# Recommender forward pass: the second layer's constant moved to tile 1, a tile's rows awaited in two parts, the first layer's first two blocks interleaved

### Which function is being tuned?

```python
emb = emb_tables[jnp.arange(NT)[None, :], categorical_input]
x = jnp.concatenate([emb.reshape(emb.shape[0], -1), numerical_input], axis=1)
h = _bn(jax.nn.relu(x @ w1.T + b1), g1, be1)          # 2353 -> 1024
h = _bn(jax.nn.relu(h @ w2.T + b2), g2, be2)          # 1024 -> 512
h = h @ w3.T + b3                                     # 512 -> 256
xc = x
for i in range(N_CROSS):                              # 3
    s = xc @ cross_alphas[i]
    xc = xc * s[:, None] + cross_bias[i] + xc
z = _bn(jnp.concatenate([xc, h], axis=1), bn_g, bn_b)
return jax.nn.sigmoid(z @ wf.T + bf)
```

### What was edited?

- The categorical indices of tile 0 come by a transfer of their own, and the constants ahead of the other tiles' indices and of `vec`; the index arithmetic waits for them separately.
- The gathers of the first 23 tables and of the last 3 count on two semaphores. The squares are taken in two parts, and a tile's first turn waits for the first part alone.
- In tiles 1 to 15 the first two blocks of the first layer are worked by turns, group by group. Groups 2 to 4 of a tile are turned inside its own first 14 steps, not at the end of the tile before. Other step numbers move with it.
- The second layer's constant: VectorE weighs and adds the eight parts of `w2_raw` in tile 1 (`shift_tmp`), and TensorE adds over the partitions with four matmuls, in place of 32 in tile 2.
- The orders of ScalarE and VectorE follow.

```diff
+    NA = NT - 3
...
-        SUM_H_AT, DOTS_AT, SPREAD_AT, SUM_W2_AT, SUM_2_AT = 18, 19, 95, 60, 40
-        Y_EVEN, Y_ODD, Y_OWN = {34: 2, 56: 3, 72: 4, 98: 5, 122: 6}, {34: 7, 56: 8, 72: 9}, {132: 0, 143: 1}
-        SHIFT2_AT = {60: 0, 70: 1, 80: 2, 90: 3}
-        TURN_AT = {112: 0, 114: 1, 141: 2, 145: 3, 149: 4}
-        SUM_X_AT = 127
+        SUM_H_AT, DOTS_AT, SPREAD_AT, SUM_W2_AT, SUM_2_AT = 27, 33, 116, 60, 40
+        Y_EVEN, Y_ODD, Y_OWN = {50: 2, 62: 3, 84: 4, 98: 5, 114: 6}, {50: 7, 86: 8, 100: 9}, {136: 0, 144: 1}
+        SHIFT2_AT = 110
+        TURN_AT, TURN_OWN = {118: 0, 120: 1}, {1: 2, 5: 3, 13: 4}
+        SUM_X_AT = 133
+        LAYER = [(m, k) for g in ([0, 1], [2], [3], [4]) for m in range(2) for h in g
+                 for k in range(GK * h, min(KT, GK * (h + 1)))]
+        LAYER += [(m, k) for m in range(2, M1) for k in range(KT)]
...
-            sp.dma_start(raw[:, :, :], cat).then_inc(s_raw, 16)
+            sp.dma_start(raw[:, 0:1, :], cat[:, 0:1, :]).then_inc(s_raw[0], 16)
+            sp.dma_start(const_sb[:, :], const).then_inc(s_const, 16)
+            sp.dma_start(raw[:, 1:TILES, :], cat[:, 1:TILES, :]).then_inc(s_raw[1], 16)
             sp.dma_start(vec_sb[:, :], vec).then_inc(s_vec, 16)
-            sp.dma_start(const_sb[:, :], const).then_inc(s_vec, 16)
...
-                    ).then_inc(s_gath[s], 16)
+                    ).then_inc(s_gath[s] if f < NA else s_rest_in[s], 16)
...
-            def sum_squares(t):
+            def sum_squares(t, part):
                 s = t % SLOTS
-                act.wait_ge(s_gath[s], landed(t))
-                act.wait_ge(s_num[s], 16 * (t // SLOTS + 1))
-                twin = (KT - 1) * PT + TWIN
-                nc.scalar.copy(nat[:, s, twin:twin + LAST], nat[:, s, D - LAST:D])
-                nc.scalar.activation(squares[:, :], nat[:, s, 0:D], ACT.Square,
-                                     accum_out=mx_x[:, t % 2:t % 2 + 1]).then_inc(s_askx, 1)
+                f = slice(0, NA * E) if part == 0 else slice(NA * E, D)
+                if part == 0:
+                    act.wait_ge(s_gath[s], landed(t))
+                else:
+                    act.wait_ge(s_rest_in[s], rest_landed(t))
+                    act.wait_ge(s_num[s], 16 * (t // SLOTS + 1))
+                    twin = (KT - 1) * PT + TWIN
+                    nc.scalar.copy(nat[:, s, twin:twin + LAST], nat[:, s, D - LAST:D])
+                nc.scalar.activation(squares[:, f], nat[:, s, f], ACT.Square,
+                                     accum_out=mx_x[:, t % 2, part:part + 1]).then_inc(s_askx, 1)
...
+                link(v.tensor_scalar(shift_tmp, w2_raw[:, 0, :], e1[:, 0:1], None, ALU.mult))
+                for k in range(1, M1):
+                    link(v.scalar_tensor_tensor(out=shift_tmp, in0=w2_raw[:, k, :], scalar=e1[:, k:k + 1], in1=shift_tmp,
+                                                op0=ALU.mult, op1=ALU.add))
+                dve.sem_inc(s_w2e, 1)
...
-                if t == 2 and n in SHIFT2_AT:
-                    m = SHIFT2_AT[n]
-                    pe.wait_ge(s_w2, 16)
-                    last = shift(side[:, SH2:SH2 + M2], w2_raw, e1, M1, [m])
-                    if m == M2 - 1:
-                        last.then_inc(s_shift2, 1)
+                if t == 1 and n == SHIFT2_AT:
+                    pe.wait_ge(s_w2e, 1)
+                    for m in range(M2):
+                        last = mm(side[:, SH2 + m:SH2 + m + 1], shift_tmp[:, m * PT:(m + 1) * PT], ones[:, 0:1],
+                                  start=True, stop=True)
+                    last.then_inc(s_shift2, 1)
...
             for t in range(1, TILES):
-                for m in range(M1):
-
-                    pe.wait_ge(s_h1, M1 * t + m - 1)
-                    for k in range(KT):
-                        if m == 0 and k % GK == 0:
-                            pe.wait_ge(s_lo, GROUPS * t + k // GK + 1)
-                        between(t, KT * m + k)
-                        first(t, m, k, k == 0)
+                for n, (m, k) in enumerate(LAYER):
+                    if k == 0:
+                        pe.wait_ge(s_h1, M1 * t + m - 1 if t > 1 else TB if m == 0 else M1 + m - 1)
+                    if m == 0 and k % GK == 0:
+                        pe.wait_ge(s_lo, GROUPS * t + k // GK + 1)
+                    between(t, n)
+                    first(t, m, k, k == 0)
```

More of the change, by code:

```diff
@@ L33, in wide_cross_mlp @@
     YBLOCKS = -(-KT // YK)
+    NA = NT - 3
+    assert NA * E >= (GROUPS - 1) * GK * PT
     SLOTS = 6
@@ L137, in wide_cross_mlp @@
         mx_w = sb("mx_w", [PT, 1])
-        mx_x, mx_h = sb("mx_x", [PT, 2]), sb("mx_h", [PT, 2])
+        mx_x, mx_h = sb("mx_x", [PT, 2, 2]), sb("mx_h", [PT, 2])
         part2 = sb("part2", [PT, 2])
@@ L159, in wide_cross_mlp @@
         pqt = sb("pqt", [PT, 3, 2])
+        shift_tmp = spread[:, 1, :, :].rearrange("p i r -> p (i r)")[:, 0:L2]
         cc_tmp = squares_sb[:, 0:3 * KT].rearrange("p (i k) -> p i k", i=3)
@@ L226, in wide_cross_mlp @@
         s_vec = sem("s_vec")
-        s_raw = sem("s_raw")
+        s_raw, s_const = [sem(f"s_raw{i}") for i in range(2)], sem("s_const")
         s_w1 = [sem(f"s_w1_{j}") for j in range(-(-KT // SHIFT))]
@@ L234, in wide_cross_mlp @@
         s_pad = sem("s_pad")
-        s_gath = [sem(f"s_gath{s}") for s in range(SLOTS)]
+        s_gath, s_rest_in = [sem(f"s_gath{s}") for s in range(SLOTS)], [sem(f"s_rest_in{s}") for s in range(SLOTS)]
         s_num = [sem(f"s_num{s}") for s in range(SLOTS)]
@@ L253, in wide_cross_mlp @@
         s_h1in = [sem(f"s_h1in{j}") for j in range(N2)]
-        s_shift2, s_shift2r = sem("s_shift2"), sem("s_shift2r")
+        s_w2e, s_shift2, s_shift2r = sem("s_w2e"), sem("s_shift2"), sem("s_shift2r")
         s_2ask, s_2sum, s_h2s = sem("s_2ask"), sem("s_2sum"), sem("s_h2s")
@@ L282, in wide_cross_mlp @@
         STEPS = KT * M1
-        SUM_H_AT, DOTS_AT, SPREAD_AT, SUM_W2_AT, SUM_2_AT = 18, 19, 95, 60, 40
-        Y_EVEN, Y_ODD, Y_OWN = {34: 2, 56: 3, 72: 4, 98: 5, 122: 6}, {34: 7, 56: 8, 72: 9}, {132: 0, 143: 1}
-        SHIFT2_AT = {60: 0, 70: 1, 80: 2, 90: 3}
-        TURN_AT = {112: 0, 114: 1, 141: 2, 145: 3, 149: 4}
-        SUM_X_AT = 127
+        SUM_H_AT, DOTS_AT, SPREAD_AT, SUM_W2_AT, SUM_2_AT = 27, 33, 116, 60, 40
[3 more added lines that the diff above has]
+        SUM_X_AT = 133
         EARLY = M1 - 3
         FIN_AT = 12
+        LAYER = [(m, k) for g in ([0, 1], [2], [3], [4]) for m in range(2) for h in g
+                 for k in range(GK * h, min(KT, GK * (h + 1)))]
+        LAYER += [(m, k) for m in range(2, M1) for k in range(KT)]
+        assert len(LAYER) == STEPS and GROUPS == 5
         def width(g):
@@ L317, in landed, with rest_landed @@
         def landed(t):
-            return 16 * NT * (t // SLOTS + 1)
+            return 16 * NA * (t // SLOTS + 1)
+        def rest_landed(t):
+            return 16 * (NT - NA) * (t // SLOTS + 1)
         @block.sync
         def _(sp):
-            sp.dma_start(raw[:, :, :], cat).then_inc(s_raw, 16)
+            sp.dma_start(raw[:, 0:1, :], cat[:, 0:1, :]).then_inc(s_raw[0], 16)
+            sp.dma_start(const_sb[:, :], const).then_inc(s_const, 16)
+            sp.dma_start(raw[:, 1:TILES, :], cat[:, 1:TILES, :]).then_inc(s_raw[1], 16)
             sp.dma_start(vec_sb[:, :], vec).then_inc(s_vec, 16)
-            sp.dma_start(const_sb[:, :], const).then_inc(s_vec, 16)
             for j in range(-(-KT // SHIFT)):
@@ L336, in spill @@
                 sp.wait_ge(s_gath[s], landed(t))
+                sp.wait_ge(s_rest_in[s], rest_landed(t))
                 sp.wait_ge(s_num[s], 16 * (t // SLOTS + 1))
@@ L526, in _ @@
             nc.scalar.activation(warm[:, :], ones[:, 0:1], ACT.Sqrt)
-            act.wait_ge(s_vec, 32)
+            act.wait_ge(s_vec, 16)
             act.wait_ge(s_w1s, 1)
@@ L530, in _ @@
                 upper_w1(k)
-            sum_squares(0)
+            for part in range(2):
+                sum_squares(0, part)
             for k in range(2, 5):
@@ L537, in _ @@
                 upper_w1(k)
-            relu_h1(0, range(M1))
-            sum_squares(1)
-            for g in range(GROUPS):
+            for part in range(2):
+                sum_squares(1, part)
+            relu_h1(0, range(TB))
+            for g in range(2):
                 upper(1, g)
+            relu_h1(0, range(TB, M1))
             for t in range(1, TILES):
+                for g in range(2, GROUPS):
+                    upper(t, g)
                 sum_squares_h(t - 1)
-                relu_h1(t, [0])
+                relu_h1(t, range(2))
                 upper_h(t - 1)
-                relu_h1(t, [1])
                 if t < TILES - 1:
@@ L556, in _ @@
                 relu_h1(t, [4])
+                if t < TILES - 1:
+                    sum_squares(t + 1, 0)
+                    relu_h1(t, [5])
                 if t % 2:
@@ L561, in _ @@
                 if t < TILES - 1:
-                    sum_squares(t + 1)
```

(77 more changed lines are left out.)

### Where does the old version spend its time?

The page is one execution under the profiler, slowest core; times in us unless marked ns, Lnnn a source line. Parts: engine busy times, 40 slices in busy tenths (PEclk is TensorE's granted clock), DMA queues, the critical chain, the costliest instruction groups (busy, mean ns, idle before and its releaser), DMA issues.

```text
span 699.8 us, 21745 instructions
## 1 busy us (share of the span) xinstructions
PE 632.5 (90%) x9510; PEld 569.2 (81%) x9510; DVE 474.4 (68%) x1378; ACT 301.3 (43%) x484; POOL 428.1 (61%) x439
## 2 busy tenths in 40 slices
PE   0049699997999999999999999999999999999997
PEld 0039699997999999999999899999999995544447
DVE  5879153766574947566586759475675878979884
ACT  0077346233543553464256335534542453543421
POOL 5777777777777777777777777777770000323360
PEclk9999889999999999999999999999999999999996
DMA  8963445443545545353533635455431048475740
GB/s 308 405 166 38 107 69 108 70 106 39 138 68 111 125 55 137 39 139 39 138 42 69 141 39 142 76 103 108 72 39 38 33 159 338 192 277 214 279 164 4
DMA packets 25939, 86.31 MB, mean 123 GB/s; under 512 B 9937, under 2 KB 10356, under 8 KB 21364
## 3 DMA queue, kind: packets, MB, share of 16 engines
q0 software_dynamic: 13312, 19.20, 24.1%
q1 hardware_dynamic: 12532, 65.72, 24.1%
HBM read 59.45 MB, written 25.43 MB: 121 GB/s over the span
## 4 chain that ended last, share of the span: by engine, by line
PE 84%; DVE 7%; POOL 3%; ACT 2%; issue 2%; DMA 1%; SPq 0%; DVEq 0%
PE acc L1179 19%; PE acc L1181 19%; PE acc L1180 19%; PE tp L1210 5%; PE yb L1255 4%; POOL nat L425 3%; PE tp L1179 2%; PE tp L1181 2%; PE tp L1180 2%; DVE xT_sb L738 2%; ACT xT_sb L465 2%; PE side L1218 1%; PE side L1217 1%; PE side L1186 1%; PE tiny L1176 1%
## 5 line engine op out<-in xcount | busy, mean ns | idle before, releaser
L425 POOL DMA_INDIRECT nat<-table,index x416 | 393.9, 947 | 130.8 <-issue 126.2
L1179 PE MATMUL acc<-xT_sb,arena 128*128 128x128 f16 x2304 | 405.3, 220 | 3.6 <-DVE xT_sb L738 3.6
L1180 PE MATMUL acc<-xT_sb,arena 128*128 128x128 f16 x2304 | 405.3, 220 | 0.0
L1181 PE MATMUL acc<-xT_sb,arena 128*128 128x128 f16 x2304 | 405.3, 220 | 0.0
L1179 PEld LDWEIGHTS acc<-xT_sb,arena 128*128 128x128 f16 x2304 | 228.0, 99 | 4.4 <-DVE arena L746 4.4
L1180 PEld LDWEIGHTS acc<-xT_sb,arena 128*128 128x128 f16 x2304 | 226.4, 98 | 1.5
L1181 PEld LDWEIGHTS acc<-xT_sb,arena 128*128 128x128 f16 x2304 | 226.2, 98 | 0.0
L477 ACT ACTIVATE arena<-acc,vec_sb,iv_h 128x128 f32<-128x128 f32 x128 | 57.7, 457 | 182.4 <-PE acc L1267 182.4
L808 DVE SCALAR_TENSOR_TENSOR yb<-spread,vec_sb,yb 128x256 f32<-128x256 f32 x304 | 126.3, 480 | 4.8 <-PE yb L1255 3.2
L433 POOL TENSOR_TENSOR arena<-arena 128x512 f16<-128x512 f32 x16 | 26.9, 1681 | 120.2 <-ACT arena L613 120.2
L465 ACT ACTIVATE xT_sb<-tp,sc_x 128x512 f16<-128x512 f32 (+1 forms) x77 | 49.6, 665 | 84.1 <-DVEq L731 59.6
(11 more groups left out here) (296 smaller groups left out, 856.6 us busy)
## 6 DMA issues: line engine op xcount, KB each, us to landing
x_spill<-nat SPq DMA_DIRECT2D x10, 1176.5 KB, 6.1
arena<-w1t SPq DMA_DIRECT2D x4, 2048.0 KB, 17.6
h_spill<-arena SPq DMA_DIRECT2D x16, 512.0 KB, 3.1
nat<-table,index POOLq DMA_INDIRECT x416
arena<-h_spill SPq DMA_DIRECT2D x3, 2048.0 KB, 7.8
xt_spill<-xT_sb SPq DMA_DIRECT2D x4, 1216.0 KB, 5.8
nat<-xt_spill SPq DMA_DIRECT2D x4, 1216.0 KB, 6.9
w_raw<-x_spill SPq DMA_DIRECT2D x4, 1176.5 KB, 5.6
```

The costliest lines, as they stand in the source:

```text
L425: nc.gpsimd.indirect_dma_start(nat[:, s, f * E:(f + 1) * E], None, table_rows, bass.IndirectOffsetOnAxis(ap=index[:, t, f:f + 1], axis=0), ...
L1179: mm(out, w(0), x(0), start=first, stop=False)
L1180: mm(out, w(0), x(1), start=False, stop=False)
L1181: return mm(out, w(1), x(0), start=False, stop=last)
```

### How fast was the old version?

| | |
|---|---|
| median of 3 runs | 702.49 us (701.81 to 703.09) |
| profiled execution, its own time | 701.63 us |
| its span in the profile | 699.8 us |
| TensorE matmul busy | 632.5 us (90%) |
| VectorE / ScalarE / GpSimd busy | 474.4 / 301.3 / 428.1 us |
| chain that ended last | PE 84%, DVE 7%, POOL 3%, ACT 2%, issue 2%, DMA 1% |
| mean granted clock of TensorE | 0.978 |

### Did it help?

Change in run time: -1.6%.

| | before | after |
|---|---|---|
| median | 702.37 us (701.81 to 703.09) | 690.52 us (689.76 to 691.59) |
| ratio after / before | | 0.9836, 95% interval 0.9814 to 0.9857 |
| span of the profiled execution | 699.8 us | 687.6 us |
| mean granted clock of TensorE | 0.978 | 0.982 |

The kernel is 11.9 us faster. First the windows of the kernel after, which answer to the earlier trace rows (stretch; length, then busy us by engine with the instructions, PEclk, DMA share, GB/s).

The account below looks back on a forecast made before the run. The prediction took the first layer to become gather-bound: some 20 us free on TensorE, the gain capped near 12 us by the last gathers, nothing changed behind tile 15. Sum 702.5 - 12 = 690.5 us, range 687 to 695.

Parts of the forecast that it names:

- a saving of some 20 us capped by the gathers at about 12: First layer: some 20 us come free on TensorE, but the last gathers cap the gain near 12 us.
- Two engines at nearly one pace: First layer: TensorE, almost always busy, and GpSimd, 32.5 us of gathers a tile, run nearly level; TensorE ends last, just.
- About 5 us at the start of tile 1: TensorE before tile 1, busy 9.3 of 16 us: earlier squares and two blocks at once save about 5 us.
- About 6.5 us for the constant, at a price of VectorE work where there is room: Second layer's constant: 64 matmul records become eight, saving about 6.5 us on TensorE for about 6 us VectorE in tile 1.
- Tile 3's stall, put down to the constant: Tile 3's start: TensorE idles 3.6 us because the constant makes VectorE late; most of that goes.
- Some 5 us from turns in the later tiles: Of the turns' 11.2 us of waits for a free bank, perhaps 5 us lie in later tiles and go.
- The last gather 1.3 us earlier, landing 2 us after its issue, rows scaled at 529.6: Last tile: last gather issued near 523.7, landing about 2 us after issue ends; rows scaled at about 529.6, not 541.4.
- Behind tile 15 nothing changes: After the first layer's last tile: no gain or loss expected.
- The other side, stalls that bring down the clock: Strongest opposing case: stalls at each tile lower the clock, VectorE's tile 1 work holds TensorE up; 704 us, slower 0.04.

### Why was the prediction right?

The main cause of the 11.9 us: with the first two blocks worked by turns, and groups 2 to 4 turned inside their own tile, TensorE no longer stands while a tile's rows are turned and split (11.2 us of waits for a bank before, none now). Together with smaller savings, told below, that puts it up to 15.4 us ahead (tile 11); then the 416 gathers, at 1.25 us each, hold it, and about 12 us are left. The cap is shown: with 24 gathers left out the kernel took 685.3 us instead of 690.5. The saving is shown less cleanly. With the blocks one after the other, and groups 2 to 4 turned a tile earlier again, it took 709.7 us, more than the 702.4 of before; but there the tile's sum stayed six steps later than before, and the waits for a bank came to 24.6 us. Without the 13.4 us that this adds, the time would be some 696 us (an estimate), still 11 us above the 685.3 that the interleaved blocks reach without the cap.

The forecast was 690.5 us and 690.52 was measured. The mechanism, a saving of some 20 us capped by the gathers at about 12, was right; without the cap the saving was 17 us (702.4 - 685.3). Some steps on the way were wrong, and the exact figure owes something to errors that cancelled.

- *Two engines at nearly one pace.* Right. Before, TensorE took 31.5 us for a tile where nothing held it, the gathers 32.5. Single losses of some 15 us, 7.0 up to the fifth block of tile 2, 5.5 from there to tile 3's and 2.1 at tile 10, hid that TensorE was the faster one.
- *About 5 us at the start of tile 1.* Right: TensorE is 2.5 us later than before at the end of tile 0 and 2.6 us earlier at the fifth block of tile 1.
- *About 6.5 us for the constant, at a price of VectorE work where there is room.* This step failed. The constant's 32 one-column matmuls, 64 records, did cost some 7 us in tile 2. But VectorE's sum was ready 3.3 us after TensorE wanted it, the eight records took 1.05 us, and behind the wait the granted clock was 0.73 and 0.85 over two stretches of 4 us. That is some 6 us (an estimate: 3.3 us, 1.05 us and the clock's 1.7 us). With the constant moved back the kernel took 689.2 us; with 24 gathers fewer it took 685.3 us with the constant moved and 685.4 without, and there the clock behind the wait fell lower, to 0.50 and 0.75. So the move was worth nothing. VectorE had room in tile 1, but not before step 110.
- *Tile 3's stall, put down to the constant.* The 3.6 us went, but the cause was misread: they stay away with the constant back in tile 2. They lay some 11 us into the tile, where TensorE waited for a bank of `yb` (the turns for the cross statistics), and not at its start. Before, VectorE had stood 3.7 us in that tile for the sum that scales the second layer, and so came late to the work that frees the bank. TensorE's waits (total us, times, longest) and VectorE's row in the kernel before:

```profile
PE yb L1255 <- DVE y_stats L812: 5.3, 2, 3.6
168.54 0.16 DVE L672 TENSOR_SCALAR bound<-tiny 128x1 f32<-128x1 f32 x1 [3.68 <-PE tiny L1176]
```

The second of the two waits, 1.7 us in tile 10, stands behind the same kind of sum for `w2`. The new order takes up both scales behind that work, and the steps of `yb` moved too; both waits are gone in every run told here, without the interleaving too. No run undid that order by itself, so it is argued and not shown that it was the order.
- *Some 5 us from turns in the later tiles.* Right in size: with 24 gathers left out the lead grows from 9.1 us at tile 3 to 16.2 at tile 15, and 2.0 of these 7.1 us come at once at tile 10, where the second wait for `yb` is gone.
- *The last gather 1.3 us earlier, landing 2 us after its issue, rows scaled at 529.6.* Each part was off. The first gather came 1.8 us earlier, the last only 0.43 us: 1.4 us were lost because some gathers took longer to issue. It landed 3.83 us after its issue began, 2.9 after its issue ended, and from there to the scaling it took 2.7 us and not 3. The rows were scaled at 531.07, so the cap lay 1.5 us later than forecast. The Trainium skill, page "DMA: Bandwidth & Descriptors", section "Anatomy of one DMA — SWDGE (gpsimd) path", gives about 2.0 us of fixed cost, setup and completion, for a DMA issued from GpSimd. The trace's 3.83 us decides here.
- *Behind tile 15 nothing changes.* Wrong by about as much the other way. From the scaling to the end it is 158.4 us before (699.8 - 541.42) and 156.5 after (687.6 - 531.07). Six more first-layer steps of 0.17 us lie ahead of the sum now, and the last turns no longer wait 0.76 us. With the sum at its new step but the blocks one after the other, where the last turn waits 1.71 us, it is 158.4 us again. This 1.9 us makes good the 1.5 of the step above.
- *The other side, stalls that bring down the clock.* In the first layer's tiles it happened in tile 1 alone. VectorE's work there did hold TensorE up, with the 0.73 and 0.85 named above, and at the tile's start, where TensorE waits 3.16 us for ScalarE, the granted clock was 0.63 from 86 to 90 us (0.50 in the same stretch before). The waits for gathers in the late tiles, spread over ScalarE's and TensorE's steps, left the granted clock at 1.00.

### What carries over to other kernels?

When two engines run at nearly one pace, price a change on the busy one against the other's last instruction: work out when the slower stream can at best deliver its last item, and cap the sum there. An average pace hides single losses, so compare the pace of an undisturbed tile with that of the stream. Moving work from a busy engine to one with idle time pays only if the result is there when the busy engine comes to it; here the wait cost 3.3 us and the clock behind it some 1.7 us more (an estimate from 0.73 and 0.85 over two stretches of 4 us).

### What did the runs show of the hardware?

VectorE's weighted sum slowed the gathers' issue. In the timeline of GpSimd in the kernel after, while the seven products ran (105.56 to 111.03), three of the four gathers that start then take 1.09 to 1.27 us instead of 0.94:

```profile
105.58 0.94 POOL L444 DMA_INDIRECT nat<-table,index  x1 [0.30 <-issue]
106.83 1.09 POOL L444 DMA_INDIRECT nat<-table,index  x1 [0.30 <-issue]
108.22 1.27 POOL L444 DMA_INDIRECT nat<-table,index  x1 [0.30 <-issue]
109.80 1.27 POOL L444 DMA_INDIRECT nat<-table,index  x1 [0.30 <-issue]
111.37 0.94 POOL L444 DMA_INDIRECT nat<-table,index  x1 [0.30 <-issue]
```

With the constant back in tile 2 none of that stretch takes over 0.95 us. Heavy DMA traffic is not the reason: that kernel moves 319 GB/s from 107 to 111 us, the kernel after 294. The Trainium skill, page "SBUF — State Buffer", section "Who interferes with whom", says that a VectorE instruction with two inputs in SBUF contends with a GpSimd instruction that reads SBUF. The products have two such inputs (`w2_raw` and the running sum), a gather reads its indices in SBUF, and the trace agrees, at 0.8 us in all. The same section infers that `tensor_tensor`, which takes only the shared read interface, does not hold up the generation of descriptors; for these gathers beside these products the measurement decides.

The indices' own transfer did not come free. With one more transfer issued ahead of them the first layer's weights landed later: VectorE's reduction of the last two parts starts at 30.85 instead of 29.12 us, and tile 0's first matmuls with it. With one transfer for all indices again it starts at 29.68 us, so some 1.2 of the 1.7 us hang on the transfers. In a kernel that the gathers do not hold, that would have counted against the change (not shown by a run).
